# Order of the last tiles in a sparse graph layer: the four tiles with three gathers each move to the middle

## What was changed

In the end the tiles are handled in the order 0 to 15, 28 to 31, 16 to 27 in place of 0 to 31. The late gathers follow this order, all three segments of one tile together; before, segments 0 and 1 of tiles 28 to 31 came first and their four segments 2 last. Groups and pairs are counted in the new order: pairs 8 and 9 are tiles 28 to 31 now, pairs 10 to 15 are tiles 16 to 27. In the last step of the stream, GpSimd issues the first of four early gathers ahead of the last degrees in place of behind them. The number of instructions of each kind stays the same.

```diff
+FULL_AT = 16
@@ make_plan
     full = [R + v for R, left in todo.items() if left for v in range(2)]
     rest = [R for R in range(TILES) if R not in full]
-    ends = rest + full
-    first = [(R, s) for R in full for s in todo[R // 2 * 2]]
-    late = [(R, NS - 1) for R in rest] + first + [(R, NS - 1) for R in full]
+    ends = rest[:FULL_AT] + full + rest[FULL_AT:]
     lasts = {R: (*todo[R // 2 * 2], NS - 1) for R in ends}
+    late = [(R, s) for R in ends for s in lasts[R]]
     return order, late, visits, ends, lasts
@@ sparse_path
-    assert ENDS == list(range(TILES))
@@ gpsimd
             for t in range(TILES):
+                if t == TILES - 1:
+                    gather(*GATHERS[t][0])
                 if t % 2 == 1:
                     degrees(t // 2)
-                for R, s in GATHERS[t]:
+                for R, s in GATHERS[t][t == TILES - 1:]:
                     gather(R, s)
                 if t % 2 == 1 and t < TILES - 1:
                     roots(t // 2)
@@ vector, the end
                 if k == GROUPS_END[q][-1]:
-                    first, m = GROUPS_END[q][0], len(GROUPS_END[q])
+                    first, m = ENDS[2 * GROUPS_END[q][0]] // 2, len(GROUPS_END[q])
                     nc.vector.scalar_tensor_tensor(
                         stat_group(q, 16, 2),
                         deg[:, 2 * first:2 * (first + m)].rearrange("p (k v) -> p k v", v=2), EPS, means(q, 1),
```

## The computation

```python
A = adj + eye(N)                      # N = 4096
deg = A.sum(axis=1)
dinv = where(deg > 0, rsqrt(deg), 0)
A = A * dinv[:, None] * dinv[None, :]
h = concatenate([x[:2048] @ weightr, x[2048:] @ weightd])
out = leaky_relu(A @ h + bias, negative_slope=0.01)
z = x + out
return (z - mean(z)) / sqrt(var(z) + 1e-5)   # per row of 256
```

## The kernel as it stood

| what | value |
|---|---|
| median of 3 runs | 300.05 us (299.18 to 301.87) |
| profiled execution, its own time | 301.91 us |
| its span in the profile | 300.3 us |
| granted TensorE clock, mean | 0.83 |
| busy: PE / DVE / ACT / POOL | 175.5 / 240.2 / 186.9 / 129.1 us |
| DMA | 93.18 MB, mean 310 GB/s |

### One profiled run, no edit

How to read it: one execution, slowest core, us unless ns; L and a number is a source line. 1 busy time by engine, 2 the same in 40 slices (tenths; PEclk the granted TensorE clock), 3 DMA queues, 4 the chain that set the end, 5 groups by cost and what they waited for, 6 DMA issues and landing times.

```text
span 300.3 us, 3064 instructions
## 1 busy us (share of the span) xinstructions
PE 175.5 (58%) x722; PEld 136.7 (46%) x722; DVE 240.2 (80%) x535; ACT 186.9 (62%) x241; POOL 129.1 (43%) x175
## 2 busy tenths in 40 slices
PE   1415515425337993549339959699898866530930
PEld 0313414324225883338228748586665544320820
DVE  1798499899989989949998996999479499994150
ACT  2457876876788877897865767798712254442051
POOL 6010101101246510510616674747677888888110
PEclk9999977576556999758957997979799999995685
DMA  6999999999999999999999999995333355555112
GB/s 230 406 414 425 413 414 422 410 418 415 403 414 411 399 415 411 411 407 416 364 372 417 406 405 404 402 400 182 89 104 107 87 186 161 153 178 161 35 70 75
DMA packets 32331, 93.18 MB, mean 310 GB/s; under 512 B 4019, under 2 KB 16950, under 8 KB 32310
## 3 DMA queue, kind: packets, MB, share of 16 engines
q1 hardware_dynamic: 23094, 76.16, 63.6%
q0 software_dynamic: 4608, 12.59, 13.9%
q10 hardware_dynamic: 4608, 4.20, 4.1%
HBM read 84.54 MB, written 8.39 MB: 310 GB/s over the span
## 4 chain that ended last, share of the span: by engine, by line
DMA 27%; DVE 27%; PE 13%; issue 12%; ACT 8%; POOL 6%; SPq 2%; ACTq 2%; DVEq 0%
DMA s_raw<-in_adj_dram 25%; DVE s_found L568 13%; ACT s_junk L306 5%; PE s_bank L419 5%; PE s_bank L371 4%; POOL s_ring L494 4%; DVE s_spread L617 3%; PE s_bank L407 3%; DMA s_ring<-rows,s_lane_idx 2%; DVE s_raw L677 2%; DVE s_stats L681 2%; SPq L239 2%; DVE s_raw L674 2%; POOL s_stats L531 1%; ACTq L279 1%
## 5 line engine op out<-in xcount | busy, mean ns | idle before, releaser
L568 DVE FIND_INDEX8 s_found<-s_ones,s_raw 128x8 uint32<-128x1416 f32 (+1 forms) x96 | 150.8, 1582 | 0.0
L306 ACT ACTIVATE s_junk<-s_raw 128x4120 bf16<-128x4120 f32 x31 | 112.9, 3641 | 39.9 <-DMA s_raw<-in_adj_dram 39.8
L494 POOL DMA_INDIRECT s_ring<-rows,s_lane_idx x96 | 95.0, 989 | 31.3 <-issue 22.7
L371 PE MATMUL s_bank<-s_weights,s_x_cols 128*128 128x256 f32 x128 | 50.5, 563 | 67.1 <-ACT s_x_cols L266 44.9
L419 PE MATMUL s_bank<-s_ring,s_spread 128*128 128x256 f32 x192 | 61.7, 417 | 24.2 <-DMA s_ring<-rows,s_lane_idx 22.5
L371 PEld LDWEIGHTS s_bank<-s_weights,s_x_cols 128*128 128x128 f32 x128 | 35.1, 286 | 76.7 <-issue 64.9
L407 PE MATMUL s_bank<-s_acc,s_ident 128*128 128x256 f32 x160 | 52.5, 412 | 6.4 <-ACT s_acc L322 6.4
L419 PEld LDWEIGHTS s_bank<-s_ring,s_spread 128*128 128x128 f32 x192 | 36.9, 204 | 39.3 <-issue 15.5
L502 POOL TENSOR_SCALAR s_deg<-s_sums 128x2 f32<-128x2 f32 x15 | 3.7, 245 | 115.0 <-ACT s_junk L306 115.0
L407 PEld LDWEIGHTS s_bank<-s_acc,s_ident 128*128 128x128 f32 x160 | 32.0, 207 | 11.3 <-ACT s_acc L322 6.9
L336 ACT ACTIVATE s_raw<-s_raw,s_stats 128x256 f32<-128x256 f32 x32 | 16.7, 590 | 24.0 <-DVE s_stats L695 24.0
(11 more groups left out here) (68 smaller groups left out, 141.9 us busy)
## 6 DMA issues: line engine op xcount, KB each, us to landing
s_raw<-in_adj_dram SPq DMA_DIRECT2D x64, 704.0 KB, 11.5
s_raw<-in_adj_dram SPq DMA_DIRECT2D x32, 640.0 KB, 9.6
s_x_all<-in_x_dram SPq DMA_DIRECT2D x8, 512.0 KB, 10.8
rows<-s_acc ACTq DMA_DIRECT2D x32, 128.0 KB, 7.2
out_dram<-s_raw SPq DMA_DIRECT2D x16, 256.0 KB, 2.6
s_ring<-rows,s_lane_idx POOLq DMA_INDIRECT x96, 4.1
s_weights<-in_L_gnn_weightr_dram SPq DMA_DIRECT2D x1, 256.0 KB, 8.4
s_weights<-in_L_gnn_weightd_dram SPq DMA_DIRECT2D x1, 256.0 KB, 14.3
```

The source lines that it names most:

```text
L306: nc.scalar.activation(junk[:, :], raw[:, t % RAW, :], ACT.Abs, accum_out=sums[:, t:t + 1]).then_inc(sum_ok, 1)
L371: i = nc.tensor.matmul(h_banks[m % 2][:, v * C:(v + 1) * C], x_cols[:, m % 2, v * KC + k, :], weights[:, side, k, :], start=(k == 0), stop ...
L494: nc.gpsimd.indirect_dma_start(rows, None, tables[s], bass.IndirectOffsetOnAxis(ap=lane_idx[:, R * NS + s:R * NS + s + 1], axis=0)).then_i ...
L568: return nc.vector.max_index(found[:, t // BATCH % 2, t % BATCH, s, :], ones[:, 0:K], seg_cols(t, s, K))
```

## On the chip

Run time went down by 0.76%.

| kernel | median | lowest and highest of 12 runs | ratio to before (95% interval) |
|---|---|---|---|
| before | 300.02 us | 298.38 to 301.87 | |
| after | 298.44 us | 295.96 to 300.26 | 0.9924 (0.9898 to 0.9951) |

The change makes the kernel faster by 0.8%, some 2.3 us by the ratio. The prediction was 296.5 us with 294.3 to 298.6: the direction is right, the time lies just inside the range, and the gain of 3.5 us was put too high. The profiled execution of the changed kernel took 300.26 us, the slowest of its runs, with a span of 298.8 us; its times are therefore read as differences within the trace.

The account below looks back on a forecast made before the run. DVE's searches and the loads bound the kernel up to the last adjacency tile; behind them, POOL's gathers and DVE's pairs. Last power at about 288.0 in place of 291.5, tail unchanged: -3.5 us, so 296.5 us, between 294.3 and 298.6.

Parts of the forecast that it names:

- POOL's pace: POOL's late gathers: gather 26 after the power at 255.98, then eleven steps of about 1.28 us, gather 37 at about 271.7.
- The cause of the gain: End of the kernel: the last tile needs one matmul after its gather instead of four tiles of five; alone some 6 us.
- What follows the last power: Tail behind POOL's last power: claimed to keep its length.
- The cause of the give-back: DVE's pair 10 needs the power issued after gather 37, ending at 273.1; then 0.8 us and five pairs of 2.8 us.
- The moved gather: Gather drawn ahead of the last degrees on POOL: fills the wait ending at 212.82, about 1.0 us off what follows.
- the spread matrices: DVE's extra spread matrices move from pairs 8 and 9 to 2 and 3, where it waits for POOL anyway.
- The forecast's way to slower: Late powers, 1.4 us for each of three groups, serialise with DVE's 3.2 us pairs: 303.5 us; slower by over 1% 0.06.

## Afterwards

### Why the prediction was right in direction and too high in size

The kernel gained 0.8%. What was gained is the tail of TensorE, 10.2 us of matmuls that were left for four tiles when the fourth last gather landed; what took part of it back is a wait of VectorE, 5.30 us, for one small operation that stands late among POOL's gathers. The forecast had both. It was too high by one step that gave nearly nothing and by POOL's pace.

**The cause of the gain, confirmed.** The forecast said that before the change the matmuls of four full tiles (those with three gathers each at the end) hang behind the last gathers, and that afterwards a single one does. Before, TensorE stood 11.76 us for the fourth gather from the end and then worked from 277.69 to 287.84; only then came the last copy (0.59 us), VectorE's last pair (3.0 us from 288.49) and POOL's last power (the -0.5 for the normalising) at 291.51. The count was slightly off: 16 matmuls were left, not 20, as the first tile was worked off but for its last one. How long they take varies with the granted clock: in the profiled execution of the kernel before with one early gather moved, the granted clock rose earlier (0.92 from 281 to 283, where it was 0.50 before up to 283) and the same 16 took 8.84 us. This tail is what the change removes; after it TensorE is through at 281.01. What follows the last power stayed as forecast, 8.8 us before and after. With the new order alone, and the moved gather undone, the kernel took 0.9924 of the time before, the same ratio as the whole change. The place of the tiles is not what this gain needs: with the full tiles left at the end and only the three gathers of each put together (and the one early gather moved), so that TensorE works them off as they land, the kernel took 0.9856 (0.9813 to 0.99).

**The cause of the give-back, confirmed.** The forecast said that VectorE would then stand in pair 10, the first pair behind the full tiles, for the power of the full tiles' group, which POOL issues only after ten more gathers, and that the end would follow from this power by the rest of that pair and five pairs of 2.8 us. The trace has this wait, 5.30 us, and five pairs behind it without one. From this power's end to the start of the last power the forecast had 14.9 us (273.1 to 288.0), and the trace has 14.86 (275.19 to 290.05); in it the rest of pair 10 took 0.6 us in place of the 0.8 forecast, and the last pair up to its power 3.0 in place of 2.8. Moving only powers moved the kernel: with this one three gathers earlier and the next group's ahead of the last two gathers it took 0.9755 (0.9703 to 0.9807), against 0.9924 (0.9898 to 0.9951) for the change as made, and from the last degree sum to the last power it took 6.6 us less than before, near the 6 us that the forecast gave the new order without this wait. With this one behind the last gather the wait was 7.80 us and the ratio 0.997 (0.9938 to 1.0002), on the slow side, though this interval just overlaps that of the change. So this order can give 2.5%, and where two powers of about 1.1 us stand holds back 1.7 of it. That the first of them alone is worth something is seen in the trace only: measured from the last degree sum, the last power came 2.4 us earlier than with the change; but its ratio of 0.9893 (0.9845 to 0.9941) does not stand clear.

**The moved gather, wrong.** The forecast gave the early gather that now stands ahead of the last degrees 1.0 us on all that follows, since it fills POOL's wait for the last degree sums. It does fill this wait, but the late gathers that follow need the last rows of h in DRAM, and these hang on the last degrees, which the move does not make earlier. It makes them a little later: the moved gather runs until 212.43 right ahead of POOL's degree steps, and the last `dinv` (the power that these end in) ends 1.86 us behind the last degree sum (215.14 less 213.28) in place of 1.55 (214.20 less 212.65). POOL waits 1.07 us for that store instead. From the last degree sum to the first late gather it is 6.91 us before and 6.73 after; of 1.0 us, 0.2 came. With the moved gather alone the kernel took 0.9979 (0.9944 to 1.0013), and its first late gather came 6.86 us behind the last degree sum. This is the step that failed.

**POOL's pace, missed.** The forecast took the time of the power of the group ahead of the full tiles (255.98) from before. From the first late gather to that power it is 36.42 us before (255.98 less 219.56) and 37.80 after (257.81 less 220.01), 1.4 us more for the same instructions. It was 37.11 to 37.82 us in all five kernels with the full tiles in the middle, and 36.42 to 36.87 in the three with them at the end. Together with the missing 0.8 us of the gather and 0.6 us by which the stream ended later in this execution, less 0.7 us by which the last stretch went faster than forecast, this is the 2.1 us by which the power of the full tiles' group missed its forecast end (275.19 for 273.1). Without the stream's 0.6 it is the 1.4 to 1.5 us by which the gain in the trace (2.1 us from the last degree sum to the last power) fell short of 3.5. Half of POOL's 1.4 us of lost pace is one gather: in POOL's timeline before the change

```profile
239.77 0.95 POOL L494 DMA_INDIRECT s_ring<-rows,s_lane_idx  x1 [0.30 <-issue]
```

and after it

```profile
240.78 1.65 POOL L493 DMA_INDIRECT s_ring<-rows,s_lane_idx  x1 [0.30 <-issue]
```

The second takes 0.70 us more. While it ran, VectorE was, later in its round than before by the four more spread matrices of the full tiles, in the two lines of its pair that have two inputs in SBUF:

```profile
239.74 1.27 DVE L618 TENSOR_SCALAR s_spread<-s_lanes,s_lane_row 128x128 f32<-128x128 f32 x6
240.92 0.69 DVE L675 SCALAR_TENSOR_TENSOR s_raw<-s_raw 128x512 f32<-128x512 f32 x1
241.64 0.88 DVE L678 SCALAR_TENSOR_TENSOR s_raw<-s_x_all,s_root,s_raw 128x256 f32<-128x256 f32 x2
```

The gather (240.78) ends at 242.43, within 0.1 us of the end of VectorE's last such instruction at 242.52. The 1.65 us appear with the new order alone and in the three kernels that only move powers (1.64 to 1.65), and not where the full tiles stay last. For VectorE the forecast's remark that the spread matrices move to a place where it waits anyway did hold in effect: it still waited 4.58 us for ScalarE ahead of pair 9, the second pair of the full tiles. Whether the move cost POOL the slow gather is open.

The Trainium skill, page "SBUF — State Buffer", section "Who interferes with whom", says that a VectorE instruction with two inputs in SBUF contends with a GpSimd instruction that reads SBUF. The row of 240.78 alone would agree with that, as the gather reads its list s_lane_idx. Other rows show that such an overlap is not enough for the 0.70 us. Ten us later in the same trace a gather runs beside the same two instructions, which start 0.11 and 0.83 us after it in place of 0.14 and 0.86, and takes 1.02 us:

```profile
250.41 1.02 POOL L493 DMA_INDIRECT s_ring<-rows,s_lane_idx  x1 [0.30 <-PE s_bank L418]
...
250.52 0.68 DVE L675 SCALAR_TENSOR_TENSOR s_raw<-s_raw 128x512 f32<-128x512 f32 x1
251.24 0.88 DVE L678 SCALAR_TENSOR_TENSOR s_raw<-s_x_all,s_root,s_raw 128x256 f32<-128x256 f32 x2
```

And the gather before the change at 239.77, with its 0.95 us, ran beside the second of them for 0.87 us:

```profile
239.85 0.88 DVE L677 SCALAR_TENSOR_TENSOR s_raw<-s_x_all,s_root,s_raw 128x256 f32<-128x256 f32 x2
```

No run here tests the overlap by itself, and what makes the one gather slow is not shown.

**The forecast's way to slower.** It said that the powers of the last groups might serialise with VectorE's pairs, at 3.2 us a pair, and end at 303.5 us. That did not come about: the pairs kept 2.8 us, and past the wait in pair 10 each power ran within the first 2 us of a pair that needs it only after them. There was something in it: once the first power was moved ahead of three gathers, the next one cost a wait of 1.21 us.

### What to carry to other kernels

When the last items of a pipeline need several inputs each, put the inputs of one item together in the queue that fetches them, before thinking about where the item stands; here that gave 1.4% (with one moved gather, which by itself gave no gain clear of noise). After every such change, look again at the small operations that share a queue with the fetches and are placed by a fixed distance: the distance that did no harm in the old order, where VectorE later waited 9.8 us for the tail anyway, held back 1.7% of the time in the new one, and the timeline of the engine that waits shows it. A filled wait is worth time only if what comes next in the queue is ready earlier too; follow its inputs back before counting it.

### What the runs showed of the hardware that was not expected

The same indirect DMA instruction takes POOL 0.94 or 0.95 us in 22 of its 40 late places after the change, 0.96 to 1.23 us in the others, and 1.65 us in one. Each of the five kernels with the full tiles in the middle has this one (1.64 to 1.65), beside the same VectorE instructions; a gather that meets them 0.03 us earlier in its course took 1.02 us.

TensorE came out of its wait of 11.76 us, before the change, at a granted clock of 0.50 (1.2 GHz), and had 1.00 (2.4 GHz) from 284 us on (columns: the stretch, its length, busy time and count of PE, PEld, DVE, ACT and POOL, granted clock, DMA share, GB/s):

```profile
277.50:280.00 2.50, 2.31 (x6) 1.86 (x7) 0.00 (x0) 0.00 (x0) 1.47 (x2) 0.50 0.24 59
...
284.00:286.00 2.00, 2.00 (x11) 1.76 (x10) 1.93 (x5) 0.00 (x0) 0.00 (x0) 1.00 0.00 0
```

The chain of waits of the kernel before shows one matmul of 256 columns early and late in the tail:

```profile
278.91 0.85 PE s_bank L407 x2
...
285.68 0.43 PE s_bank L407 x2
```

The same matmul takes 0.85 us at the lower clock and 0.43 at the higher, so a tail at the lower clock takes twice as long. With the full tiles last and their gathers together, all of the 5.5 us of the tail was at the lower clock (0.50 from 280 to 286.1), though no wait of TensorE that its timeline shows in the 18 us ahead of it was longer than 1.13 us: it was busy for 2.93 us of each 5 from 267 to 277, still at 1.00, and for 1.59 us of the 3 from 277 to 280, at 0.88.
